# Local attention of a fused four-layer kernel: work regrouped over pairs of steps, and the row maximum split by bank

## The chip, the cores and the metric

One core of one Trainium2 chip runs the whole program. The metric is device time in microseconds of one execution; the time before is the median of three runs, 1665.87 us (1664.88 to 1667.81).

## The reference

Four residual blocks on x of shape 8 x 512 x 256, each fed with a layer-normalised x: (1) a gated recurrence with local attention, (2) a causal attention with a mixture of experts, (3) a retention layer, (4) a SwiGLU with integer weights. The change touches only the local attention of block 1, cut here to what it computes (`recK`, `recV` are the initial 32 rows and the 512 rows of the recurrence, for each of 4 states):

```python
idx = 1 + jnp.arange(t_pad)[:, None] + jnp.arange(L)[None, :]        # L = 32
uk = recK[:, :, idx]
uv = recV[:, :, idx]
Q = jnp.einsum('ntc,hdc->nhtd', Xp, w_Q)                            # 8 heads, d = 64
scores = jnp.einsum('nhtd,netld->nhtel', Q, uk) / jnp.float32(np.sqrt(DK))
probs = jax.nn.softmax(scores.reshape(n, H, t_pad, E * L), axis=-1).reshape(scores.shape)
Y = jnp.einsum('nhtel,netld->nthd', probs, uv).reshape(n, t_pad, H * DV)
return (Y @ w_O)[:, :t]
```

So each token looks at 32 positions of 4 states, 128 keys, in 8 heads, and the result is projected and added to x.

## The kernel before, in words

The program is a row of stages; each stage is a block in which every engine runs its own written-out list of instructions, and semaphores alone tie the lists together. The stage of the change is `window_attention` (from line 614). It starts when the recurrence has left keys and values in `Rec` (keys on partitions 0 to 63, values on 64 to 127, four states side by side), and runs from about 222 us to 574 us of the execution.

The tile of work is a block of 32 tokens, split into two halves (`u`) of 16 tokens by 8 heads, 128 rows each. A half sees 48 positions of 4 states, 192 keys, of which the first and last 16 are partly masked. Two blocks make a *pair* `p`; there are 8 sequences of 8 pairs, 64 pairs in all. In one *step* of its loop TensorE works on several pairs at different depths:

- `scores(p)` (lines 720 and 726): the mask by a small bf16 product, then four products of 64 rows. It fills both banks of `psS`, one for each half `u`, and tells `s_ready`. It may only start when ScalarE has read the last pair out of `psS` (`e_done`), since there is one `psS`.
- VectorE `maxima(p)` (line 846): one reduction over both banks gives the negated maxima `nm`. ScalarE `exponentials(p)` (line 814): four instructions, one for each block and half, each with its sums. VectorE `inverted` (line 850) turns the sums over, GpSimd (line 684) multiplies them in.
- `transposes(p)` (line 738) turns the 128x384 probabilities of each block, VectorE `turned` (line 856) copies them to `PT`.
- `values(p)` (lines 750 and 757) multiplies by V: first full-height products, then half-height ones for the 16 middle positions. ScalarE `turned` (line 823) copies the result to `YT`.
- `project(n, half)` (line 770): two of the four products by `w_O` for 128 tokens; line 861 adds the result to x.
- `make` (lines 701 and 705): during the 8 steps of one sequence the 13 operands of the next are made one at a time through the single bank `psB`: 8 products for Q and 5 groups of turns for V. ScalarE copies each out (lines 800 and 804) before the next may begin (`b_evac`).

The order is written by hand. The table `made_at` numbers the places 0 to 15 of a sequence, two for each step: an even place lies ahead of `scores`, an odd one at the end of the step. `values` lags `scores` by 3 pairs, and both halves of a projection lie between the scores of an even pair and those of the next odd one.

Of the kernel before, what the change touches and what calls it, by code (L numbers as in the profile page):

```python
# [21 lines left out]
ALU = mybir.AluOpType  # L22
ACT = mybir.ActivationFunctionType
AX = mybir.AxisListType

P = 128
NB, T, D = 8, 512, 256
# [586 lines left out]
def window_attention(k, w):  # L614
# [3 lines left out]
    nc, a = k.nc, k.a  # L618
# [3 lines left out]
    EDGE = QUERIES * E0  # L622
    PAIRS = NB * NQ // 2
    IN_T = NQ // 2
    LAG = 5
    NV = (NQ + 1 + 3) // 4

    made_at = {1: ("Q", 0), 2: ("Q", 1), 4: ("V", 0), 5: ("Q", 2), 6: ("Q", 3), 7: ("V", 1), 8: ("V", 2),
               9: ("Q", 4), 10: ("Q", 5), 11: ("V", 3), 12: ("V", 4), 13: ("Q", 6), 14: ("Q", 7)}
    order = [made_at[q] for q in sorted(made_at)]  # L630
    MADE = len(order)
    assert MADE == H0 + NV and QB == L0 == 2 * QUERIES
    scale = 1.0 / 8.0
    with ExitStack() as ctx:
# [3 lines left out]
        V = [k.sb(ctx, f"V{r}", [P, NQ + 1, DK]) for r in range(2)]  # L638
        hidden = k.sb(ctx, "hidden16", [P, 2, 2, EDGE], BF16)
        query = k.sb(ctx, "query16", [P, P], BF16)  # L640
        nm = k.sb(ctx, "nm", [P, 2, 2])
# [3 lines left out]
        PT = [k.sb(ctx, f"PT{x}", [P, 3, P]) for x in range(4)]  # L645
# [3 lines left out]
        psO = k.ps(ctx, "psO", [P, 2, 512])  # L649
        psZ = k.ps(ctx, "psZ", [P, 512])  # L650
        psB = k.ps(ctx, "psB", [P, 512])
        both = psS[:, :, 0:2 * KEYS].rearrange("p u (i c) -> p u i c", i=2)
# [10 lines left out]
        def batches(p):  # L663

            return [(2 * p + i, i, 2 * (p % IN_T) + i) for i in range(2)]
# [22 lines left out]
        def _(pe):  # L688
# [52 lines left out]
            def values(p):  # L741
                pe.wait_ge(p_evac, 2 * p + 2)
                if p >= 1:
                    pe.wait_ge(y_evac, 2 * p)
                of = V[p // IN_T % 2]
                HG = P // 2
                for g, i, q in batches(p):
                    for u in range(2):
                        for hg in range(2):
                            pe.matmul(psO[hg * HG:(hg + 1) * HG, u, i * HG:(i + 1) * HG], of[:, q + u, :],  # L750
                                      PT[g % 4][:, 2 * u, hg * HG:(hg + 1) * HG], start=(i == 0), stop=False,
                                      skip_group_check=True)
                for g, i, q in batches(p):
                    for hg in range(2):
                        for u in range(2):
                            rows = slice(u * HG, (u + 1) * HG)
                            mm = pe.matmul(psO[hg * HG:(hg + 1) * HG, u, i * HG:(i + 1) * HG], of[rows, q + 1 - u, :],
                                           PT[g % 4][rows, 1, hg * HG:(hg + 1) * HG], start=False, stop=(i == 1),
                                           skip_group_check=True)
                mm.then_inc(o_ready, 1)  # L760

            def project(n, half):

                if half == 0:
                    pe.wait_ge(y_evac, 4 * n + 4)
                    if n >= 1:
                        pe.wait_ge(z_added, n)
                u = n % TS
                for c in (2 * half, 2 * half + 1):
                    mm = pe.matmul(psZ[:, 0:D], YT[:, c, u * P:(u + 1) * P], wo[:, c, :], start=(c == 0), stop=(c == 3))  # L770
                if half == 1:
                    mm.then_inc(z_ready, 1)

            for n in range(MADE):
                make(0, n, opening[n % len(opening)], len(opening))
            for p in range(PAIRS + LAG - 1):
                following = p // IN_T + 1
                if 0 <= p - 3 < PAIRS:
                    values(p - 3)
                if p >= LAG and p % 2 == 1:  # L780
                    project((p - LAG) // 2, 1)
                if following < NB and 2 * (p % IN_T) in made_at:
                    make(following, order.index(made_at[2 * (p % IN_T)]))
                if p < PAIRS:
                    scores(p)
                if 0 <= p - 1 < PAIRS:
                    transposes(p - 1)
                if p >= LAG - 1 and p % 2 == 0:
                    project((p - LAG + 1) // 2, 0)
                if following < NB and 2 * (p % IN_T) + 1 in made_at:  # L790
                    make(following, order.index(made_at[2 * (p % IN_T) + 1]))

        @block.scalar
        def _(act):

            def made(t, n, bank=psB):
                what, part = order[n]
                act.wait_ge(b_ready, t * MADE + n + 1)
                if what == "Q":
                    ins = nc.scalar.activation(QT[t % 2][:, :, part, :], bank[:, 0:T // 2].rearrange("d (b t) -> d b t", b=NQ),  # L800
                                               ACT.Copy, scale=scale)
                else:
                    n = min(4, NQ + 1 - 4 * part)
                    ins = nc.scalar.copy(V[t % 2][:, 4 * part:4 * part + n, :],
                                         bank[:, 0:n * P].rearrange("p (n c) -> p n c", c=P)[:, :, DK:P])
                ins.then_inc(b_evac, 1)

            def exponentials(p):
                act.wait_ge(m_ready, p + 1)
                for g, i, _ in batches(p):  # L810
                    if g >= 4:
                        act.wait_ge(p_ready, g - 3)
                    for u in range(2):
                        nc.scalar.activation(probs[:, g % 4, u, :], both[:, u, i, :], ACT.Exp, bias=nm[:, u, i:i + 1],  # L814
                                             accum_out=sums[:, g % 4, u:u + 1]).then_inc(e_done, 1)

            def turned(p):
                act.wait_ge(o_ready, p + 1)
                n = p // 2
                if n >= TS:  # L820
                    act.wait_ge(z_ready, n - TS + 1)
                for _, i, q in batches(p):
                    nc.scalar.copy(YT[:, :, q * QB:(q + 1) * QB].rearrange("p h (u t) -> p h u t", u=2),
                                   psO[:, :, i * P // 2:(i + 1) * P // 2].rearrange("p u (h t) -> p h u t", h=4)).then_inc(y_evac, 1)

            for n in range(MADE):
                made(0, n, opening[n % len(opening)])
            for p in range(PAIRS + 3):
                following = p // IN_T + 1
                if p >= 3:  # L830
                    turned(p - 3)
                if following < NB and 2 * (p % IN_T) in made_at:
                    made(following, order.index(made_at[2 * (p % IN_T)]))
                if p < PAIRS:
                    exponentials(p)
                if following < NB and 2 * (p % IN_T) + 1 in made_at:
                    made(following, order.index(made_at[2 * (p % IN_T) + 1]))

        @block.vector
        def _(dve):  # L840

            def maxima(p):
                dve.wait_ge(s_ready, p + 1)
                if p >= 1:
                    dve.wait_ge(e_done, 4 * p)
                nc.vector.tensor_reduce(nm[:, :, :], both, AX.X, ALU.max, negate=True).then_inc(m_ready, 1)  # L846

            def inverted(g):
                dve.wait_ge(e_done, 2 * g + 2)
                nc.vector.reciprocal(rs[:, g % 4, :], sums[:, g % 4, :]).then_inc(rs_done, 1)  # L850

            def turned(g):
                dve.wait_ge(p_ready, g + 1)
                if g >= 4:
                    dve.wait_ge(o_ready, (g - 4) // 2 + 1)
                nc.vector.tensor_copy(PT[g % 4][:, :, :], psP[g % 2][:, 0:3, :]).then_inc(p_evac, 1)

            def add(n):
                dve.wait_ge(z_ready, n + 1)
                x = k.X[:, n, :]  # L860
                nc.vector.tensor_tensor(x, x, psZ[:, 0:D], ALU.add).then_inc(x_added, 1)
                dve.wait_ge(x_added, n + 1)
                nc.vector.bn_stats(k.BST[:, n, :], x).then_inc(z_added, 1)

            for p in range(PAIRS + LAG - 1):
                if p < PAIRS:
                    maxima(p)
                for i in range(2):
                    if 0 <= p - 1 < PAIRS:
                        turned(2 * p - 2 + i)  # L870
                    if p < PAIRS:
                        inverted(2 * p + i)
                if p >= LAG and p % 2 == 1:
                    add((p - LAG) // 2)


def position_attention(k, expert_w):
# [1662 lines left out]
```

## Time and profile before

| what | value |
|---|---|
| median of the runs | 1665.87 us |
| the profiled execution, its own time | 1666.36 us |
| its span | 1664.2 us |
| TensorE matmul, busy share of the span | 92% |
| TensorE weight loads | 77% |
| VectorE, ScalarE, GpSimd | 56%, 36%, 41% |
| granted TensorE clock, mean | 0.966 of full speed |

The shares are means over stages with different limits, so what a change in one stage is worth is read from that stage's stretch of the trace. "PE" is a matmul and "PEld" the loading of its stationary operand, which runs ahead of it; the starts of the loads give the order and pace of TensorE best, since the ends of matmuls are modelled. A tile such as 128\*64 after the operation's name is the part of the array in use, rows by columns.

### The profile page before, as it was taken

Reading aid. Unit: us, or ns where it says so; the run is one execution under the profiler, and the core shown is the slowest. Engines: PE = TensorE matmul, PEld = TensorE weight load, DVE = VectorE, ACT = ScalarE, POOL = GpSimd, SP = SyncE. Lnnn points to the kernel's source line nnn. Section 1 sums busy time; section 2 is a strip of 40 time slices with the busy share of each in tenths; the row PEclk is TensorE's granted clock in tenths of the full one; section 3 lists DMA queues with packets and bytes.
Section 4 is the critical chain, followed back from the end, with each engine's and each line's share of the span. In section 5 each row is a group of like instructions: output and inputs, shape, how many; then the busy total and the mean of one; then the engine's idle time right before and its main releaser. Section 6 shows DMA issues by size and latency. Waiting matters only on the chain. (4 is left out here: it accounts for less than half of the span.)

```text
span 1664.2 us, 36504 instructions
## 1 busy us (share of the span) xinstructions
PE 1535.7 (92%) x13306; PEld 1273.8 (77%) x13306; DVE 931.5 (56%) x2222; ACT 598.5 (36%) x1806; POOL 683.7 (41%) x818
## 2 busy tenths in 40 slices
PE   8999979999999888788689999997999999999998
PEld 6777756666666646777589999985888888888887
DVE  6545524444445586995755455436565655556552
ACT  2333325444454465445611111112333333333331
POOL 3222213323333287993243333316445454544431
PEclk9999979999999989889689999999999999999999
DMA  7667621111110001021513222211000000000000
GB/s 197 125 130 123 114 47 28 28 28 28 28 28 1 18 1 51 23 77 55 186 60 125 73 71 71 75 53 33 21 29 22 25 28 19 28 19 28 23 8 14
DMA packets 91849, 89.02 MB, mean 53 GB/s; under 512 B 11760, under 2 KB 81520, under 8 KB 90960
## 3 DMA queue, kind: packets, MB, share of 16 engines
q1 hardware_dynamic: 70608, 53.96, 13.9%
q0 software_dynamic: 6480, 17.70, 3.8%
q10 hardware_dynamic: 14640, 15.72, 2.7%
q8 instruction: 79, 1.29, 0.3%
q14 instruction: 42, 0.34, 0.1%
HBM read 43.57 MB, written 22.02 MB: 39 GB/s over the span
## 5 line engine op out<-in xcount | busy, mean ns | idle before, releaser
L684 POOL TENSOR_TENSOR probs<-probs,rs 128x384 f32<-128x384 f32 x128 | 104.5, 827 | 235.0 <-DVE rs L850 234.9
L2054 PE MATMUL n_psS<-f_XT,wgu 128*128 128x128 f32 x1536 | 182.2, 275 | 0.9 <-ACT f_XT L2174 0.8
L2054 PEld LDWEIGHTS n_psS<-f_XT,wgu 128*128 128x128 f32 x1536 | 176.6, 192 | 1.7 <-ACT f_XT L2174 1.6
L814 ACT ACTIVATE probs<-psS,nm 128x192 f32<-128x192 f32 x256 | 104.3, 419 | 103.5 <-DVE nm L846 103.5
L1712 POOL DMA_INDIRECT XE<-token_rows,held x71 | 71.2, 1003 | 161.4 <-PE e_psX L1731 145.4
L846 DVE TENSOR_REDUCE nm<-psS 128x4 f32<-128x768 f32 x64 | 61.3, 958 | 132.7 <-PE psS L726 131.1
L1741 PE MATMUL e_psH<-e_XT,e_W 128*128 128x128 f32 x1136 | 133.0, 275 | 0.8 <-DVE e_W L1813 0.8
L1741 PEld LDWEIGHTS e_psH<-e_XT,e_W 128*128 128x128 f32 x1136 | 129.8, 192 | 1.0 <-DVE e_W L1813 1.0
L1751 PE MATMUL e_psY<-w_experts,e_HT 128*128 x568 | 128.4, 379 | 0.0
L457 PE MATMUL psKV<-wkv,XT 128*128 128x384 f32 (+1 forms) x384 | 120.5, 464 | 0.8 <-ACT XT L507 0.8
L1782 ACT ACTIVATE e_HT<-e_psH 128x512 f32<-128x512 f32 x71 | 42.3, 597 | 215.3 <-PE e_psH L1741 215.3
L1751 PEld LDWEIGHTS e_psY<-w_experts,e_HT 128*128 128x128 f32 x568 | 105.2, 190 | 12.9
L1813 DVE COPY e_W<-w_experts 128x1024 f32 x71 | 72.2, 1026 | 58.6 <-PE e_psH L1741 56.8
L2274 POOL TENSOR_TENSOR n_inv<-n_var,n_mhalves 128x16 f32<-128x16 f32 x32 | 95.8, 2993 | 20.1 <-DVE n_var L2396 20.0
L984 POOL TENSOR_TENSOR prodS<-w_experts 128x256 f32<-128x256 f32 x112 | 86.9, 806 | 28.2 <-ACT w_experts L1157 21.1
L457 PEld LDWEIGHTS psKV<-wkv,XT 128*128 128x128 f32 x384 | 71.4, 193 | 34.4 <-ACT XT L507 1.7
L2333 DVE TENSOR_TENSOR n_ST<-n_psS,causal 128x512 f32<-128x512 f32 x128 | 79.5, 683 | 23.1 <-PE n_psS L2013 23.1
L411 POOL TENSOR_TENSOR GB<-own,KD 128x512 f32<-128x512 f32 x32 | 34.1, 1065 | 140.9 <-DMA KD<-KV 140.9
L2124 PE MATMUL n_psQK<-wd,f_HT 128*128 128x256 f32 x384 | 88.4, 380 | 1.8 <-DVE f_HT L2354 1.3
L989 POOL TENSOR_TENSOR prodV<-a_PR,w_experts 128x256 f32<-128x256 f32 x112 | 74.8, 696 | 24.5 <-issue 22.5
L2124 PEld LDWEIGHTS n_psQK<-wd,f_HT 128*128 128x128 f32 x384 | 72.7, 190 | 12.0 <-DVE f_HT L2354 2.2
L466 PE MATMUL psC<-GB,KD 128*128 128x64 f32 x512 | 66.5, 287 | 8.5 <-POOL GB L411 8.5
(291 smaller groups left out, 3368.3 us busy)
## 6 DMA issues: line engine op xcount, KB each, us to landing
KD<-KV SPq DMA_DIRECT2D x256, 66.0 KB, 2.5
expert_out<-YE ACTq DMA_DIRECT2D x35, 256.0 KB, 2.2
w_experts<-in_w ACTq DMA_DIRECT2D x10, 512.0 KB, 4.2
K<-Rec SPq DMA_DIRECT2D x8, 544.0 KB, 6.3
X<-in_x SPq DMA_DIRECT2D x8, 512.0 KB, 7.1
x_turned<-XT SPq DMA_DIRECT2D x32, 128.0 KB, 2.3
XS<-x_turned SPq DMA_DIRECT2D x8, 512.0 KB, 4.7
token_rows<-o_XN SPq DMA_DIRECT2D x32, 128.0 KB, 1.7
```

The costliest lines, as they stand in the source:

```text
L457: mm = pe.matmul(psKV[n][:, 0:last - h0 * P], XT[:, c.u, h, :], wkv[:, h, h0 * P:last], start=(h == 0), stop=(h == KC - 1))
L684: nc.gpsimd.tensor_tensor(probs[:, g % 4, :, :], probs[:, g % 4, :, :], bc(rs[:, g % 4, :].unsqueeze(2), [P, 2, KEYS]), ALU.mult).then_inc ...
L814: nc.scalar.activation(probs[:, g % 4, u, :], both[:, u, i, :], ACT.Exp, bias=nm[:, u, i:i + 1], accum_out=sums[:, g % 4, u:u + 1]).then_i ...
L984: return eng.tensor_tensor(fwd(dst), q, bc(kk, [P, NKV, QG, HD]), ALU.mult)
L989: return eng.tensor_tensor(fwd(dst), bc(p, [P, NKV, QG, HD]), bc(v, [P, NKV, QG, HD]), ALU.mult)
L1741: mm = pe.matmul(psH[g % 2][j][:, m, :], W1[:, j, kc, m * P:(m + 1) * P], XT[:, g % 2, kc, j * P:(j + 1) * P], start=(m == 0 and kc == 0), ...
L1751: mm = pe.matmul(psY[g % 2][:, j, :], HT[:, g % 2, j, m, :], w2[:, m * D:(m + 1) * D], start=(j == 0 and m == 0), stop=(j == tiles(g)[-1] ...
L1813: nc.vector.tensor_copy(W1[:, j, :, :].rearrange("p k n -> p (k n)"), w[:, bass.ds(expert(g * 2 + j), 1), 0:KC * FE].rearrange("p a n -> p ...
L2054: mm = pe.matmul(bank[:, m * P:(m + 1) * P], wgu[:, h, f:f + P], FT[:, h, :], start=(m == 0 and h == 0), stop=(m == HALF - 1 and h == KC - ...
L2124: mm = pe.matmul(psY, HT[:, m, :], wd[:, m, :], start=(m == 0), stop=(m == M - 1))
L2274: nc.gpsimd.tensor_tensor(inv[:, :], var[:, :], mhalves[:, :], ALU.pow).then_inc(inverse_done, 1)
L2333: nc.vector.tensor_tensor(ST[:, r, :, :, :].rearrange("p c a t -> p (c a) t"), psS[r][:, :].rearrange("p (n t) -> p n t", t=P), bc(causal[ ...
```

## The change

The work is the same; the lists are written in another order, and one VectorE instruction is cut in two.

1. Each step of TensorE now holds scores, at most one early product for the next sequence, transposes, half a projection, values, and at most one late product. `values` lags `scores` by 2 pairs instead of 3. The tables `early` and `late` replace `made_at`: the groups for V stand behind `scores`, the products for Q (but the second) at the end of the step.
2. In `values` the half-height products come first, the full-height ones after them.
3. The maximum is taken in two instructions, one for each bank; the exponentials go bank by bank, each two behind their own maximum. The sums of a block are now complete with the third (first block) or fourth (second block) exponential.

```diff
-    made_at = {1: ("Q", 0), 2: ("Q", 1), 4: ("V", 0), 5: ("Q", 2), 6: ("Q", 3), 7: ("V", 1), 8: ("V", 2),
+    early = {1: ("Q", 1), 2: ("V", 0), 3: ("V", 1), 4: ("V", 2), 5: ("V", 3), 6: ("V", 4)}
+    late = {0: ("Q", 0), 1: ("Q", 2), 2: ("Q", 3), 3: ("Q", 4), 4: ("Q", 5), 5: ("Q", 6), 6: ("Q", 7)}
...
                 for g, i, q in batches(p):
-                    for u in range(2):
-                        for hg in range(2):
-                            pe.matmul(psO[hg * HG:(hg + 1) * HG, u, i * HG:(i + 1) * HG], of[:, q + u, :],
-                                      PT[g % 4][:, 2 * u, hg * HG:(hg + 1) * HG], start=(i == 0), stop=False,
-                                      skip_group_check=True)
-                for g, i, q in batches(p):
                     for hg in range(2):
                         for u in range(2):
                             rows = slice(u * HG, (u + 1) * HG)
-                            mm = pe.matmul(psO[hg * HG:(hg + 1) * HG, u, i * HG:(i + 1) * HG], of[rows, q + 1 - u, :],
-                                           PT[g % 4][rows, 1, hg * HG:(hg + 1) * HG], start=False, stop=(i == 1),
+                            pe.matmul(psO[hg * HG:(hg + 1) * HG, u, i * HG:(i + 1) * HG], of[rows, q + 1 - u, :],
+                                      PT[g % 4][rows, 1, hg * HG:(hg + 1) * HG], start=(i == 0), stop=False,
+                                      skip_group_check=True)
+                for g, i, q in batches(p):
+                    for u in range(2):
+                        for hg in range(2):
+                            mm = pe.matmul(psO[hg * HG:(hg + 1) * HG, u, i * HG:(i + 1) * HG], of[:, q + u, :],
+                                           PT[g % 4][:, 2 * u, hg * HG:(hg + 1) * HG], start=False, stop=(i == 1),
                                            skip_group_check=True)
...
-            for p in range(PAIRS + LAG - 1):
-                following = p // IN_T + 1
-                if 0 <= p - 3 < PAIRS:
-                    values(p - 3)
-                if p >= LAG and p % 2 == 1:
-                    project((p - LAG) // 2, 1)
-                if following < NB and 2 * (p % IN_T) in made_at:
-                    make(following, order.index(made_at[2 * (p % IN_T)]))
+            for p in range(PAIRS + 4):
+                following, at = p // IN_T + 1, p % IN_T
                 if p < PAIRS:
                     scores(p)
-                if 0 <= p - 1 < PAIRS:
+                if following < NB and at in early:
+                    make(following, order.index(early[at]))
+                if 1 <= p <= PAIRS:
                     transposes(p - 1)
-                if p >= LAG - 1 and p % 2 == 0:
-                    project((p - LAG + 1) // 2, 0)
-                if following < NB and 2 * (p % IN_T) + 1 in made_at:
-                    make(following, order.index(made_at[2 * (p % IN_T) + 1]))
+                if p >= 4:
+                    project(p // 2 - 2, p % 2)
+                if 2 <= p < PAIRS + 2:
+                    values(p - 2)
+                if following < NB and at in late:
+                    make(following, order.index(late[at]))
...
             def exponentials(p):
-                act.wait_ge(m_ready, p + 1)
-                for g, i, _ in batches(p):
-                    if g >= 4:
-                        act.wait_ge(p_ready, g - 3)
-                    for u in range(2):
+                if p >= 2:
+                    act.wait_ge(p_ready, 2 * p - 2)
+                for u in range(2):
+                    act.wait_ge(m_ready, 2 * p + u + 1)
+                    for g, i, _ in batches(p):
                         nc.scalar.activation(probs[:, g % 4, u, :], both[:, u, i, :], ACT.Exp, bias=nm[:, u, i:i + 1],
                                              accum_out=sums[:, g % 4, u:u + 1]).then_inc(e_done, 1)
...
-                nc.vector.tensor_reduce(nm[:, :, :], both, AX.X, ALU.max, negate=True).then_inc(m_ready, 1)
+                for u in range(2):
+                    nc.vector.tensor_reduce(nm[:, u, :], both[:, u, :, :], AX.X, ALU.max, negate=True).then_inc(m_ready, 1)
 
             def inverted(g):
-                dve.wait_ge(e_done, 2 * g + 2)
+                dve.wait_ge(e_done, g // 2 * 4 + g % 2 + 3)
```

ScalarE's loop follows the same two tables: the copy of an early product stands ahead of the exponentials, that of a late one behind them.

Three places in the lists. The first is TensorE before, in a step of an even pair and the start of the next, from the transposes (`psP`) on; `psZ` is the projection, `psB` the operand for the next sequence, `psO` the values:

```order
L738 MATMUL psP<-ident,probs 128x128 x6
L770 MATMUL psZ<-wo,YT 128x256 x2
L701 MATMUL psB<-XS,wq 64x256 x4
L750 MATMUL psO<-PT,V 64x64 x8
L757 MATMUL psO<-PT,V 64x64 x8
L770 MATMUL psZ<-wo,YT 128x256 x2
L701 MATMUL psB<-XS,wq 64x256 x4
L720 MATMUL psS<-hidden,query 128x2x2x64 x2
```

Both halves of the projection and two products for Q stand between one pair's scores and the next's; the following step has neither.

The second is TensorE after, a step of the same sequence, from the early product to the next scores:

```order
L704 MATMUL psB<-ident,Rec 128x128 x4
L737 MATMUL psP<-ident,probs 128x128 x6
L769 MATMUL psZ<-wo,YT 128x256 x2
L750 MATMUL psO<-PT,V 64x64 x8
L756 MATMUL psO<-PT,V 64x64 x8
L700 MATMUL psB<-XS,wq 64x256 x4
L719 MATMUL psS<-hidden,query 128x2x2x64 x2
```

One half of the projection has moved to each step, a group for V lies ahead of the transposes, and the full-height values (now line 756) lie directly ahead of a product for Q.

The third is ScalarE, before, around two pairs' exponentials (`probs`):

```order
L814 ACTIVATE probs,sums<-psS,nm 128x192 x4
L804 COPY V<-psB 128x256
L823 COPY YT<-psO 128x4x32 x2
L804 COPY V<-psB 128x64
L814 ACTIVATE probs,sums<-psS,nm 128x192 x4
L800 ACTIVATE QT<-psB 128x16x16
L823 COPY YT<-psO 128x4x32 x2
L800 ACTIVATE QT<-psB 128x16x16
```

Here TensorE makes the copied groups for V at the end of a step or ahead of the scores, and the copies lie behind one pair's exponentials. ScalarE after, at the same part of a sequence:

```order
L801 COPY V<-psB 128x256
L811 ACTIVATE probs,sums<-psS,nm 128x192 x4
L797 ACTIVATE QT<-psB 128x16x16
L820 COPY YT<-psO 128x4x32 x2
L801 COPY V<-psB 128x64
L811 ACTIVATE probs,sums<-psS,nm 128x192 x4
```

As many copies lie between two pairs' exponentials as before; the one directly ahead of them is now that of a group that TensorE makes behind the same pair's scores.

## Rows read from the trace of the kernel before

**Rows 1.** Busy us (instructions) by stretch: PE, PEld, DVE, ACT, POOL; PEclk, DMA, GB/s.

```profile
235.00:560.00 325.00, 294.97 (x3765) 215.91 (x3767) 160.76 (x371) 161.89 (x717) 102.83 (x126) 1.00 0.09 23
...
1200.00:1400.00 200.00, 200.00 (x1925) 172.59 (x1924) 117.25 (x292) 65.31 (x175) 97.95 (x98) 1.00 0.08 24
```

**Rows 2.** All instructions of line 720: duration min/median/max ns, first and last start.

```profile
L720 PE MATMUL psS<-hidden,query x128: 266/279/280, 235.0 to 559.9; 64*128 64x256 bf16 x128
```

**Rows 3.** Waits, 235 to 560 us: engine, line, releaser, total us, times, longest.

```profile
PE psS L720 <- ACT probs L814: 14.8, 17, 1.6
...
PE psB L705 <- ACT V L804: 11.6, 14, 0.8
```

**Rows 4.** Timeline, weight loads of TensorE: start us, us, engine, line, operation.

```profile
403.80 0.64 PEld L738 LDWEIGHTS psP<-ident,probs 128*128 128x128 f32 x6 [0.23 <-issue]
404.41 0.73 PEld L770 LDWEIGHTS psZ<-wo,YT 128*128 128x128 f32 x4
405.47 0.63 PEld L701 LDWEIGHTS psB<-XS,wq 128*64 128x64 f32 x8 [0.33 <-issue]
406.17 0.71 PEld L750 LDWEIGHTS psO<-PT,V 128*64 128x64 f32 x16
406.95 0.32 PEld L757 LDWEIGHTS psO<-PT,V 64*64 64x64 f32 x16
407.34 0.73 PEld L770 LDWEIGHTS psZ<-wo,YT 128*128 128x128 f32 x4
408.40 0.63 PEld L701 LDWEIGHTS psB<-XS,wq 128*64 128x64 f32 x8 [0.33 <-issue]
409.42 0.10 PEld L720 LDWEIGHTS psS<-hidden,query 64*128 64x128 bf16 x2 [0.39 <-issue]
...
410.28 0.64 PEld L738 LDWEIGHTS psP<-ident,probs 128*128 128x128 f32 x6 [0.22 <-issue]
411.09 0.55 PEld L750 LDWEIGHTS psO<-PT,V 128*64 128x64 f32 x16 [0.17 <-issue]
```

**Rows 5.** Timeline, weight loads around a group of value turns.

```profile
389.80 0.47 PEld L705 LDWEIGHTS psB<-ident,Rec 128*128 128x128 f32 x4
...
390.44 0.55 PEld L750 LDWEIGHTS psO<-PT,V 128*64 128x64 f32 x16 [0.17 <-issue]
```

**Rows 6.** Timeline, the chain of one short step.

```profile
551.50 0.10 PEld L720 LDWEIGHTS psS<-hidden,query 64*128 64x128 bf16 x2 [0.33 <-issue]
...
552.49 0.96 DVE L846 TENSOR_REDUCE nm<-psS 128x4 f32<-128x768 f32 x1 [1.69 <-PE psS L726]
...
553.48 0.42 ACT L814 ACTIVATE probs<-psS,nm 128x192 f32<-128x192 f32 x1 [2.47 <-DVE nm L846]
...
554.42 0.17 DVE L850 RECIPROCAL rs<-sums 128x2 f32<-128x2 f32 x1 [0.52 <-ACT probs L814]
...
554.67 1.63 POOL L684 TENSOR_TENSOR probs<-probs,rs 128x384 f32<-128x384 f32 x2 [2.97 <-DVE rs L850]
...
554.99 0.21 ACT L814 ACTIVATION_READ_ACCUMULATOR probs<-psS,nm 128x1 f32 x1
...
555.25 0.10 PEld L720 LDWEIGHTS psS<-hidden,query 64*128 64x128 bf16 x2 [1.14 <-ACT probs L814]
```

**Rows 7.** Groups by line, 235 to 560 us: busy us, mean ns, idle before.

```profile
L846 DVE TENSOR_REDUCE nm<-psS 128x4 f32<-128x768 f32 x63 | 60.3, 957 | 131.0 <-PE psS L726 129.4
...
L856 DVE COPY PT<-psP 128x384 f32<-128x384 f32 x124 | 68.2, 550 | 0.3 <-PE psO L757 0.3
```

**Rows 8.** Timeline, from the first weight load of a product to its copy.

```profile
381.26 0.42 PEld L705 LDWEIGHTS psB<-ident,Rec 128*128 128x128 f32 x4 [0.97 <-ACT V L804]
...
381.95 0.37 ACT L804 COPY V<-psB 128x256 f32<-128x256 f32 x1 [0.41 <-PE psB L705]
...
387.31 0.63 PEld L701 LDWEIGHTS psB<-XS,wq 128*64 128x64 f32 x8 [0.33 <-issue]
...
388.45 0.38 ACT L800 ACTIVATE QT<-psB 128x256 f32<-128x256 f32 x1 [1.62 <-PE psB L701]
```

More of the change, by code:

```diff
@@ L624, in window_attention @@
     IN_T = NQ // 2
-    LAG = 5
     NV = (NQ + 1 + 3) // 4
-    made_at = {1: ("Q", 0), 2: ("Q", 1), 4: ("V", 0), 5: ("Q", 2), 6: ("Q", 3), 7: ("V", 1), 8: ("V", 2),
-               9: ("Q", 4), 10: ("Q", 5), 11: ("V", 3), 12: ("V", 4), 13: ("Q", 6), 14: ("Q", 7)}
-    order = [made_at[q] for q in sorted(made_at)]
+    early = {1: ("Q", 1), 2: ("V", 0), 3: ("V", 1), 4: ("V", 2), 5: ("V", 3), 6: ("V", 4)}
+    late = {0: ("Q", 0), 1: ("Q", 2), 2: ("Q", 3), 3: ("Q", 4), 4: ("Q", 5), 5: ("Q", 6), 6: ("Q", 7)}
+    order = [at[w] for w in range(IN_T) for at in (early, late) if w in at]
     MADE = len(order)
@@ L828, in _ @@
             for p in range(PAIRS + 3):
-                following = p // IN_T + 1
+                following, at = p // IN_T + 1, p % IN_T
                 if p >= 3:
                     turned(p - 3)
-                if following < NB and 2 * (p % IN_T) in made_at:
-                    made(following, order.index(made_at[2 * (p % IN_T)]))
+                if following < NB and at in early:
+                    made(following, order.index(early[at]))
                 if p < PAIRS:
                     exponentials(p)
-                if following < NB and 2 * (p % IN_T) + 1 in made_at:
-                    made(following, order.index(made_at[2 * (p % IN_T) + 1]))
+                if following < NB and at in late:
+                    made(following, order.index(late[at]))
         @block.vector
@@ L863, in add @@
                 nc.vector.bn_stats(k.BST[:, n, :], x).then_inc(z_added, 1)
-            for p in range(PAIRS + LAG - 1):
+            for p in range(PAIRS + 4):
                 if p < PAIRS:
@@ L868, in _ @@
                 for i in range(2):
-                    if 0 <= p - 1 < PAIRS:
+                    if 1 <= p <= PAIRS:
                         turned(2 * p - 2 + i)
@@ L872, in _ @@
                         inverted(2 * p + i)
-                if p >= LAG and p % 2 == 1:
-                    add((p - LAG) // 2)
+                if p >= 5 and p % 2 == 1:
+                    add((p - 5) // 2)
 def position_attention(k, expert_w):
```

## The prediction, made before the changed kernel was run

> **What bounds the kernel now.** I read the stretches first, then the waits inside the one that the change touches, then the timeline of single steps. The stage runs 64 steps, whose first scores start at 235.0 us and last at 559.9 [rows 2] (two instructions of line 720 to a step): 324.9 us for 63 steps, 5.16 us each. TensorE's matmuls are busy 295.0 of 325.0 us there, VectorE, ScalarE and GpSimd half or less, at full granted clock [rows 1]. The reader is to see two kinds of step. In a long one [rows 4] TensorE waits for nobody: from one transposes (403.80) to the next (410.28) is 6.48 us, back to back. In a short one [rows 6] it runs dry: scores start at 551.50, the next at 555.25, with 1.14 us of idle charged to ScalarE. The waits say the same in sum [rows 3]: 14.8 us at the scores for the exponentials, 11.6 us at a second V group for the copy of the first. Long and short alternate because both projection halves and most Q products fall between an even pair's scores and the next. So the stage is bound by TensorE's list in one step and by the chain scores, maximum, exponentials in the next.
>
> **The pieces of TensorE.** From start to start of their loads [rows 4]: scores 0.86 (409.42 to 410.28); transposes 0.61 ahead of the projection, but 0.81 ahead of the values, which use another tile shape; half a projection 1.06; a Q product 1.02 ahead of the scores, and Q with the full-height values, same shape, 1.48 for both (405.47 to 406.95); half-height values 0.39. So a change of tile shape costs 0.81 - 0.61 = 0.20, and full-height values alone 1.48 - 1.02 = 0.46, or 0.66 with a change behind them. A V group takes 0.64 with a change behind it [rows 5], 0.44 without; the group of the sixth place has one turn of four, 0.11.
>
> **The chain.** In rows 6: scores start, 0.99, the maximum 0.96, then 0.03 and four exponentials in 1.72 (553.48 to 555.20), then 0.05: 3.75 us. After, the first maximum reads 384 columns instead of 768. Its cost is bounded by the whole (0.957) and half of it (0.48); I take 0.55, the PSUM copy of 384 columns [rows 7]. The second half ends at most 0.55 later, ahead of the third exponential, which is 0.8 behind the first. The chain is 0.99 + 0.55 + 0.03 + 1.72 + 0.05 = 3.34 us, 0.41 shorter; VectorE does 0.14 more, beside other work.
>
> **The new steps**, with TensorE never waiting; all hold scores, transposes, half a projection and values, 0.86 + 0.61 + 1.06 + 0.39 = 2.92 ahead of the full-height part:
> - place 0, late Q: 2.92 + 1.48 = 4.40
> - place 1, two Q: 4.40 + 1.02 = 5.42
> - places 2 to 5, V and Q: 4.40 + 0.44 = 4.84, four times
> - place 6, the short V: 4.51
> - place 7, no product: 2.92 + 0.66 = 3.58
>
> Sum 37.27 us. Does anything wait? Where V is made, ScalarE's copy stands ahead of the exponentials. A copy starts 0.69 behind a V group's first load and 1.14 behind a Q's [rows 8]. So in a V step the copy starts at 0.86 + 0.69 = 1.55 and ends at 1.93, behind the first maximum (1.54): the exponentials begin at about 1.95 and end at 3.67, 1.2 us before the next scores at 4.84. At place 1 it is 0.86 + 1.14 + 0.38 = 2.38, end 4.1 against 5.42. `psB` must be free for the early product at 0.86: the late Q started 1.02 ahead of the scores, its copy starts at 0.12 and ends at 0.50. The two copies to `YT` follow, about 1.0, ahead of the exponentials, and the projection wants them at 1.5 or later. VectorE is in the same order as before; the add and statistics fall at the end of odd steps.
>
> GpSimd is the one thing late. Its first instruction now waits for the third exponential instead of the second. In rows 6 the reciprocal begins at 554.42, GpSimd 0.25 later, 1.63 for both. Third exponential at 3.29 - 0.41 = 2.88, reciprocal 2.91, GpSimd 3.16 to 4.79, seen at 4.85 from the scores' start. The second block's transposes come 1.17 into the next step. After a step of 4.4 or more this is covered; after place 7 (3.58) it lacks 0.1, so a sequence takes 37.4. In the last sequence, which makes nothing, the step settles where step = (4.85 - step) + 2.42 (half the transposes, projection, values): 3.63.
>
> **The sum.** Seven sequences 7 x 37.4 = 261.8; seven steps of the last, 25.4; the first four steps lack projections (4 x 1.06) and two of them values, partly replaced by waits for the first tokens and exponentials: -2, between 0 and -4. Together 285.2 against 324.9: -39.7. The opening makes the same 13 products with Q and V alternating, ten changes of shape instead of six, 4 x 0.20, say +1 (0 to 2). The tail behind the last scores waits for the same GpSimd pass as before: 0. That is -38.7 on the profiled execution's 1666.36, so 1627.7, and since it stands 0.5 above the median of the runs, 1627 us.
>
> Unseen are the changes 128x128 to 64x64 (projection to half-height values) and 64x64 to 128x64, one each a step. At nothing each would save 63 x 0.2 = 12.6, both 25; at twice the seen price they cost as much. I take 0.20, the step of rows 4 at which half-height values are followed by the projection having much the same length.
>
> Counting the other way: idle of 26.4 us goes [rows 3], and a sequence has 33 changes of shape instead of 43, 10 x 0.20 x 7 = 14.0, together 40.
>
> TensorE idles only 325.0 - 295.0 = 30.0 us in the stage [rows 1], yet I forecast 39 back; the rest is time in which the array empties between shapes while rows still count it busy. The Trainium skill, Perfetto Trace Analysis, section Identifying the Most-Contended Engine, says that matmul busy share is a poor measure of headroom, since pipelined matmuls look otherwise in a trace, and that the share of weight loads should be used: here 215.9 of 325. By that rule 30.0 is no cap; if the busy row were right, it would be, and the time 1666.4 - 30 + 1 = 1637, which I put among the rivals.
>
> **The rivals.**
> - *Smaller gain (12%).* The idle of 30.0 is the cap, or one of the two unseen changes costs double: 1637 to 1640. For it: neither change occurs in the rows. Against it: every change that does costs much the same.
> - *The chain still holds the steps with V (5%).* The copy ahead of the exponentials comes late, scores wait as now, and only the 14.0 of saved changes remains: 1652. It needs ScalarE 1.2 us later than rows 8 give.
> - *Larger gain (5%).* The unseen changes overlap: 1627 - 12.6 = 1614 or less.
> - *Slower (4%).* The ring through the single `psB`: late Q (1.14 to its copy, 0.40), V (0.69, 0.30), exponentials 1.77, then TensorE up to the next late Q, 3.8 us: 8.1 us for two steps, where TensorE alone needs 9.7. It would decide above 9.7 and lose above 10.3, 1.1 us more at each of its two copies; at 10.5 a pair of steps the stage takes 331 us, 1672. ScalarE is busy 162 of 325 us, which speaks against such delays.
>
> That the clock gives way to denser work I hold unlikely: from 1200 to 1400 us TensorE is busy throughout at full clock [rows 1].
>
> **Chances.** The forecast, 1618 to 1635, holds 74%. Range 1618 to 1645: it takes in the smaller gain, and leaves out the rest. What a measurement can tell from no change is 0.2%, 3.3 us. Faster 94%, the same 2%, slower 4%.
>
> **What would show it.** Steps of about 4.4, 5.4, 4.8 (four), 4.5 and 3.6 us; no wait left at the scores for exponentials nor at a V group for a copy; maxima of about 0.55 us, 128 of them; the stage's matmuls busy nearly all the time at clock 1.0; small waits of the transposes for GpSimd in the last sequence. Half-height values longer than 0.39, or projections longer than 1.06, would show the unseen changes to cost more. A row of scores waiting for ScalarE would show the chain wrong.

## The result, and the profile after

The changed kernel took 1627.62 us (median of 4 runs, 1622.41 to 1629.18) against 1666.64 us before on the same chip: a ratio of 0.9761, 95% interval 0.9737 to 0.9785. The forecast was 1627. The profiled execution took 1627.85 us with a span of 1625.7, so 38.5 us less span than before. Where they went, from the starts of rows in both traces:

| stretch | before | after | difference |
|---|---|---|---|
| span's start to the first product for Q | 222.52 | 224.60 | +2.1 |
| to the first scores (the opening) | 12.52 | 13.36 | +0.8 |
| to the last scores (63 steps) | 324.82 | 284.77 | -40.05 |
| to the next stage's first product (the tail) | 14.95 | 13.43 | -1.5 |
| to the span's end | 1089.4 | 1089.6 | +0.2 |

Nearly all of it lies in the 63 steps. The view of line 720 before [rows 2] is line 719 now; first and last start are its last two numbers:

```profile
L719 PE MATMUL psS<-hidden,query x128: 279/280/280, 238.0 to 522.7; 64*128 64x256 bf16 x128
```

The stretch, in the columns of [rows 1]:

```profile
238.00:523.00 285.00, 281.96 (x3761) 208.01 (x3763) 159.46 (x434) 159.07 (x716) 100.72 (x126) 1.00 0.10 27
```

TensorE's matmuls are busy for all but 3.0 us, at full clock, 2.6 of which are one wait for tokens at the start. The busy time itself fell from 295.0 to 282.0 us with the same products in it but one half of a projection (3765 and 3761 instructions), so the gain of 40 us is larger than the 30.0 us of idle that there were. The Trainium skill, Perfetto Trace Analysis, section Identifying the Most-Contended Engine, holds the busy share of matmuls to be a poor measure of headroom; this trace agrees.

The waits of TensorE in the stage [rows 3]:

```profile
PEld psS L719 <- issue: 17.7, 46, 0.4
...
PEld psO L750 <- DVE PT L854: 9.0, 27, 0.3
...
PEld psP L737 <- POOL probs L683: 2.1, 11, 0.3
PEld psS L719 <- ACT probs L811: 1.7, 4, 0.7
...
PE psS L719 <- ACT probs L811: 0.3, 1, 0.3
```

The 14.8 us at the scores are 0.3, and of the 11.6 us at a V group nothing is left. What stands in their place is GpSimd ahead of the transposes, 2.1 us in 11 waits. The rows with "issue" are no waits for another engine: they are gaps at a change of tile shape. So are the 9.0 us put down to VectorE's copy `PT`: a gap there is 0.33 us long in all 27 cases, as in the step below, where no engine is named.

One step with a V group and a product for Q, weight loads of TensorE in order of time [rows 4, 5]:

```profile
400.36 0.42 PEld L704 LDWEIGHTS psB<-ident,Rec 128*128 128x128 f32 x4 [0.23 <-issue]
400.75 0.69 PEld L737 LDWEIGHTS psP<-ident,probs 128*128 128x128 f32 x6
401.40 0.73 PEld L769 LDWEIGHTS psZ<-wo,YT 128*128 128x128 f32 x4
402.47 0.32 PEld L750 LDWEIGHTS psO<-PT,V 64*64 64x64 f32 x16 [0.33 <-issue]
402.86 0.55 PEld L756 LDWEIGHTS psO<-PT,V 128*64 128x64 f32 x16
403.32 0.64 PEld L700 LDWEIGHTS psB<-XS,wq 128*64 128x64 f32 x8
404.34 0.10 PEld L719 LDWEIGHTS psS<-hidden,query 64*128 64x128 bf16 x2 [0.39 <-issue]
...
405.21 0.42 PEld L704 LDWEIGHTS psB<-ident,Rec 128*128 128x128 f32 x4 [0.23 <-issue]
```

From V group to V group it is 4.85 us, and nothing in it waits for another engine. From start to start the projection ahead of the half-height values takes 1.07, these 0.39, the full-height values 0.46, the product 1.02: the two changes of shape that no row of before had shown cost no more than those that were seen.

The chain, in a step of the last sequence [rows 6] (the maximum's two instructions stand in one row, x2):

```profile
518.89 0.10 PEld L719 LDWEIGHTS psS<-hidden,query 64*128 64x128 bf16 x2 [0.21 <-ACT probs L811]
...
519.88 1.02 DVE L844 TENSOR_REDUCE nm<-psS 128x2 f32<-128x384 f32 x2
...
520.53 0.42 ACT L811 ACTIVATE probs<-psS,nm 128x192 f32<-128x192 f32 x1 [1.23 <-DVE nm L844]
...
522.04 0.21 ACT L811 ACTIVATION_READ_ACCUMULATOR probs<-psS,nm 128x1 f32 x1
```

and the group of the maxima [rows 7]:

```profile
L844 DVE TENSOR_REDUCE nm<-psS 128x2 f32<-128x384 f32 x126 | 64.4, 552 | 95.5 <-PE psS L725 95.0
```

Half a maximum takes 0.552 us, and the exponentials start 0.65 behind the start of the first one, where the prediction had 0.58. Scores to exponentials is 1.64 and not 2.0 as before, and the whole chain is 1.64 + 1.72 + 0.05 = 3.41 us (the 0.05 from [rows 6]).

### The profile page after: what moved, and what is told of

The parts are those of the page before. It is cut to its first block and busy times, and to the rows that moved or that the text cites. A ratio compares the mean times of both kernels' runs of the same rounds, so it can differ in the third digit from the quotient of the medians.

```text
span 1625.7 us, 36568 instructions
## 1 busy us (share of the span) xinstructions
PE 1524.5 (94%) x13306; PEld 1266.7 (78%) x13306; DVE 927.9 (57%) x2286; ACT 595.6 (37%) x1806; POOL 682.0 (42%) x818
## 5 line engine op out<-in xcount | busy, mean ns | idle before, releaser
L844 DVE TENSOR_REDUCE nm<-psS 128x2 f32<-128x384 f32 x128 | 65.4, 552 | 96.6 <-PE psS L725 96.1
```

## The steps of one sequence, in all kernels

The main measure of the experiments is the length of the eight steps of a sequence, between the starts of the scores' first loads (the fourth sequence of each trace; the others are the same to 0.05 us but for the first, the last and one step of e1). The whole time of runs of one kernel differs by up to 11 us (e7: 1625.20 to 1635.85), these steps by hundredths.

| kernel | 0 | 1 | 2 | 3 | 4 | 5 | 6 | 7 | sum |
|---|---|---|---|---|---|---|---|---|---|
| before | 6.51 | 3.76 | 6.48 | 4.60 | 6.49 | 4.27 | 6.49 | 3.81 | 42.41 |
| after | 4.57 | 5.42 | 4.85 | 4.85 | 4.85 | 4.84 | 4.52 | 3.55 | 37.45 |
| e1: before + split maximum | 6.71 | 3.41 | 6.78 | 4.27 | 6.48 | 3.93 | 6.49 | 3.48 | 41.55 |
| e2: after, one maximum | 4.44 | 5.42 | 4.85 | 4.85 | 4.85 | 4.85 | 4.51 | 3.82 | 37.59 |
| e3: after, old order of values | 4.72 | 5.57 | 5.00 | 5.00 | 4.99 | 5.00 | 4.67 | 3.54 | 38.49 |
| e4: after, projection halves together | 5.50 | 4.56 | 5.71 | 3.98 | 5.72 | 3.98 | 5.38 | 3.47 | 38.30 |
| e5: after, Q early and V late | 4.41 | 5.15 | 5.14 | 5.15 | 5.15 | 4.82 | 4.56 | 4.56 | 38.94 |
| e6: after, half-height values last | 4.57 | 5.43 | 4.84 | 4.85 | 4.85 | 4.84 | 4.52 | 3.55 | 37.45 |
| e7: after + two extra copies | 4.58 | 5.42 | 4.85 | 4.85 | 4.85 | 4.84 | 4.52 | 3.55 | 37.46 |
| e8: after + four extra copies | 4.57 | 5.43 | 5.68 | 5.68 | 5.68 | 5.69 | 4.70 | 3.55 | 40.98 |
| e9: after, values of two pairs together | 3.55 | 6.12 | 3.99 | 5.55 | 3.99 | 5.55 | 3.66 | 4.29 | 36.70 |

## The experiments

The theory: wherever a step's list on TensorE is longer than the chain from scores to exponentials, the list sets the pace, products and changes of tile shape added up; the chain counts only in a step whose list is shorter. The rival: the chain sets the pace, and the gain came from cutting it by the split maximum. A third view was that the even spread of the projection is all of it.

### The split maximum alone, and the order alone

e1 puts the third part of the change into the kernel before:

```diff
-                nc.vector.tensor_reduce(nm[:, :, :], both, AX.X, ALU.max, negate=True).then_inc(m_ready, 1)
+                for u in range(2):
+                    nc.vector.tensor_reduce(nm[:, u, :], both[:, u, :, :], AX.X, ALU.max, negate=True).then_inc(m_ready, 1)
```

with the loop of the exponentials and the wait of the reciprocals that go with it.

> The order of before, with the maximum and the exponentials of after. Theory (TensorE's list sets the pace wherever it is longer than the chain): the chain of a short step falls by 0.41 us, but the two short steps of 3.75 and 3.81 us give most of it back, since GpSimd's second pass is seen 4.85 us behind the scores and the next transposes then wait some 0.3 us for it; the two with V keep it. About 1.0 us a sequence, 7 to 8 us in all: 1659. Rival (the chain set the pace, so its cut is where the gain came from): half of the gain or more, below 1650.

1662.03 us, ratio 0.9969 (0.9954 to 0.9983). A sequence fell by 0.86 us (expected 1.0), and the 63 steps by 4.7, from 324.8 to 320.2, where 7 to 8 were expected: the first sequence gained nothing and the last grew by 0.3. The table shows the giving back: the short steps 1 and 7 lose 0.35 and 0.33 us, and the long steps behind them grow by 0.30 (place 2) and 0.20 (place 0). The waits of e1 name the cause:

```profile
PE psS L720 <- ACT probs L814: 8.7, 11, 1.2
PEld psP L738 <- POOL probs L684: 8.4, 34, 0.3
PE psB L705 <- ACT V L804: 7.1, 14, 0.8
```

The transposes wait 8.4 us for GpSimd, where it was 0.2 us before; the scores still wait 8.7 us for exponentials. A chain that is cut ends in a wait for the next thing that was hidden behind it.

e2 is the other half: the order of after with these lines undone.

> The order of after, with the one maximum and the exponentials of before. Theory: only a step without a product is shorter than the chain of 3.75 us, so place 7 of a sequence grows from 3.54 to 3.75 and the last seven steps to 3.75, while place 0 loses its wait for GpSimd (4.57 to 4.40): within 2 us of after, 1627 to 1630. Rival (the cut of the chain brought the gain): 1640 or more.

1632.42 us, ratio 0.9798 (0.9775 to 0.9821). That is 2 us above the expected range, but the interval overlaps that of after. In its trace the 63 steps take 286.5 us against 284.8, and the span of the profiled execution, the fastest of the four, is 1625.6 against 1625.7. Place 7 is 3.82 (the chain's 3.75 was expected), place 0 is 4.44 without the wait for GpSimd (4.40 was expected). So the new order brings nearly all; by the steps the split is worth 1.7 us with it. The rival falls: on its own the split does little, and without it the gain stays. The lag of 2 pairs instead of 3 is in every run of the new order; what it does alone is not shown.

### The shapes

e3 puts the full-height values first again; the half-height ones follow, and end the group.

```diff
                 for g, i, q in batches(p):
+                    for u in range(2):
+                        for hg in range(2):
+                            pe.matmul(psO[hg * HG:(hg + 1) * HG, u, i * HG:(i + 1) * HG], of[:, q + u, :],
+                                      PT[g % 4][:, 2 * u, hg * HG:(hg + 1) * HG], start=(i == 0), stop=False,
+                                      skip_group_check=True)
+                for g, i, q in batches(p):
                     for hg in range(2):
                         for u in range(2):
...
```

> After, but the full-height values first and the half-height ones behind them, as before. Theory: values and the late product for Q no longer share a shape, so each of the 49 steps with a late product has one change of shape more, 0.16 to 0.20 us: 8 to 10 us above after, 1636, and each such step 5.0 instead of 4.85. Rival (a change of shape is hidden while TensorE's array works, and only waits count): same as after.

1634.01 us, ratio 0.9804 (0.9781 to 0.9826). Every step with a late product is 0.15 us longer, 1.04 us a sequence for seven changes of shape, and place 7, which has none, is the same. Its weight loads show where:

```profile
404.38 0.55 PEld L749 LDWEIGHTS psO<-PT,V 128*64 128x64 f32 x16 [0.33 <-issue]
405.00 0.32 PEld L756 LDWEIGHTS psO<-PT,V 64*64 64x64 f32 x16
405.39 0.63 PEld L700 LDWEIGHTS psB<-XS,wq 128*64 128x64 f32 x8
406.40 0.10 PEld L719 LDWEIGHTS psS<-hidden,query 64*128 64x128 bf16 x2 [0.38 <-issue]
```

The full-height values take 0.62 ahead of another shape, and took 0.46 ahead of the same one.

e5 has the products for Q behind the scores and the groups for V at the end of the step, with 11 more changes of shape in a sequence.

```diff
-    early = {1: ("Q", 1), 2: ("V", 0), 3: ("V", 1), 4: ("V", 2), 5: ("V", 3), 6: ("V", 4)}
-    late = {0: ("Q", 0), 1: ("Q", 2), 2: ("Q", 3), 3: ("Q", 4), 4: ("Q", 5), 5: ("Q", 6), 6: ("Q", 7)}
+    early = {1: ("Q", 1), 2: ("Q", 2), 3: ("Q", 3), 4: ("Q", 4), 5: ("Q", 5), 6: ("Q", 6), 7: ("Q", 7)}
+    late = {0: ("Q", 0), 1: ("V", 0), 2: ("V", 1), 3: ("V", 2), 4: ("V", 3), 5: ("V", 4)}
```

> After, but the products for Q early (behind the scores) and the groups for V late: the same work in each step but one, 11 more changes of shape in a sequence. Theory: the exponentials now wait for the copy of a product for Q and end 4.1 us behind the scores, still covered by steps of 4.6 us or more; only the changes cost, 2.0 us a sequence, 14 us in all: about 1641, steps of 5.2 us with both. Rival (ScalarE's copy ahead of the exponentials binds): a wait of the scores for the exponentials appears, and the time is 1650 or more.

1637.83 us, ratio 0.9821 (0.9787 to 0.9854). A sequence is 1.49 us longer; with the 0.16 that place 0 gained, since place 7 is no longer short, 1.65 for 11 changes, again 0.15 each. The expected 2.0 priced them at 0.20. The scores waited for exponentials once, 1.1 us, in the whole stage, so ScalarE's longer copy did not bind.

e6 splits the values: full-height, late product, half-height, then the scores.

```diff
...
                 if following < NB and at in late:
                     make(following, order.index(late[at]))
+                if 2 <= p < PAIRS + 2:
+                    halves(p - 2)
```

> After, but in a step the order is full-height values, late product for Q, half-height values, then the next scores. Theory (a change from 64*64 to 64*128 costs what the other changes do): as many changes as after, the same steps of 4.85, within 2 us of after. Rival (the array need not empty where the number of rows stays 64): 0.2 us less in each of 63 steps, 12 us below after, 1615.

1625.11 us, ratio 0.9747 (0.9714 to 0.9781); the 63 steps take 284.81 against 284.77.

```profile
402.66 0.32 PEld L760 LDWEIGHTS psO<-PT,V 64*64 64x64 f32 x16 [0.39 <-issue]
403.06 0.10 PEld L719 LDWEIGHTS psS<-hidden,query 64*128 64x128 bf16 x2
```

The half-height values take 0.40 ahead of the scores, and took 0.39 ahead of the full-height values: from 64\*64 to 64\*128 costs as much as to 128\*64. The Trainium skill, TensorEngine Tiling (Array Packing), Tiling Modes, says that a change of the tiling mode, not of the tile alone, drains TensorE: by that rule there was nothing to win, and this trace agrees, with 0.15 us as the price that e3 and e5 give.

### How much of it is the even spread

e4 puts both projection halves into the even step.

```diff
-                if p >= 4:
-                    project(p // 2 - 2, p % 2)
+                if p >= 4 and p % 2 == 0:
+                    project(p // 2 - 2, 0)
+                    project(p // 2 - 2, 1)
```

> After, but both halves of a projection in the even step. TensorE's list as a whole is the same. Theory: an odd step with a product is still longer than the chain, so only place 7 and the odd steps of the last sequence, which fall to 2.7 us of list, stretch to the chain's 3.34, and the next transposes wait 0.3 us for GpSimd: 9 us above after, 1636. Rival (the even spread is what the gain rests on): most of the gain is gone, 1650 or more.

1636.95 us, ratio 0.9831 (0.9803 to 0.9859). A sequence is 0.85 us longer, as expected; long and short steps are back (5.7 and 4.0), and that costs nothing as long as the short one holds more than the chain. Only place 7 does not: 3.47 instead of the 2.7 us of its list, and the next step waits for GpSimd. The waits of the 63 steps show it, 11 of them at the scores: seven behind a place 7, three in the last sequence and one in the first:

```profile
PE psS L719 <- ACT probs L812: 7.8, 11, 0.9
```

In the last sequence, which makes nothing, the steps alternate 4.7 and 3.4, near the chain's 3.41. The 63 steps take 9.5 us more than after, and 9 were expected. So evenness is a means: what counts is that no step's list is shorter than the chain.

### How long the chain may get

e7 and e8 lengthen the chain by work for ScalarE that nobody reads, at four places of seven sequences: two copies in e7, four in e8.

```diff
...
+                if p < PAIRS - IN_T and 2 <= at <= 5:
+                    for n in range(2):
+                        nc.scalar.copy(spare[:, p % 2 * 4 + n, :], wq[:, 0, :])
                 if p < PAIRS:
                     exponentials(p)
```

> After, with two extra copies of 512 elements on ScalarE ahead of the exponentials at places 2 to 5 of seven sequences (28 steps), their output unused. Theory: they take about 1.1 us, the exponentials end at about 4.7 us behind the scores, still ahead of the next scores at 4.85: 0 to 3 us above after. Rival (the chain is the pace): 28 x 1.1 = 31 us above after.

> The same with four extra copies, about 2.2 us. Theory: 1.2 us are covered and the rest shows, 28 x 0.9 = 25 us above after, 1653, with the scores of those steps waiting for the exponentials. Rival (ScalarE has more slack than the rows give): less than 10 us.

e7: 1630.02 us, ratio 0.9771 (0.9727 to 0.9815), steps to the hundredth those of after in six of the seven sequences, though 28 x 1.14 = 32 us of work were put in the chain. The exception speaks for the theory too: in the first sequence, where places 2 and 3 hold no projection yet and their list takes 3.98 us, they rose to 4.65, the length of the chain with the copies in it (0.05 and the 4.59 from scores to the end of the last exponential in a later step). e8: 1652.33 us, ratio 0.9907 (0.9875 to 0.9939), the four steps 0.83 us longer and place 6 another 0.18; 28 x 0.83 + 7 x 0.18 = 24.5 us, and 1.7 more, since places 2 and 3 of the first sequence grew by 1.70 each. ScalarE in e8, in one such step whose scores started 5.68 us ahead of the last row:

```profile
410.26 0.37 ACT L802 COPY V<-psB 128x256 f32<-128x256 f32 x1 [0.73 <-PE psB L705]
410.53 2.18 ACT L834 COPY spare<-wq 128x512 f32<-128x512 f32 x4
...
412.61 0.42 ACT L812 ACTIVATE probs<-psS,nm 128x192 f32<-128x192 f32 x1
...
414.11 0.22 ACT L812 ACTIVATION_READ_ACCUMULATOR probs<-psS,nm 128x1 f32 x1
...
414.38 0.10 PEld L720 LDWEIGHTS psS<-hidden,query 64*128 64x128 bf16 x2 [1.22 <-ACT probs L812]
```

The scores follow the last exponential by 0.05, and TensorE idles. The cover is 2.08 (four copies, start to start) less 0.83, 1.25 us; the prediction had said 1.2.

### A further version

With the list as the bound, fewer changes of shape are what is left. e9 multiplies the values of two pairs together in the odd steps; `psO` has room for both, `PT` gets six buffers instead of four.

```diff
...
-                if 2 <= p < PAIRS + 2:
-                    values(p - 2)
+                if p % 2 == 1 and 3 <= p < SINGLE + 2:
+                    values([p - 3, p - 2])
+                if SINGLE + 2 <= p < PAIRS + 2:
+                    values([p - 2])
...
```

> After, but in the first seven sequences the values of two pairs are multiplied together in the odd steps (half-height of both, then full-height of both), so that an even step has two changes of shape less and an odd one the same number. Theory (shape changes and the wait for GpSimd are what is left): the eight steps of a sequence take 3.6, 6.1, 4.0, 5.5, 4.0, 5.5, 3.65 and 4.2 us, 36.5 against 37.5 after, since the wait at place 0 goes too: 7 us below after, about 1620. Rival (the shorter even steps fall under the chain of scores, copy and exponentials, 3.7 us): no gain, or slower than after.

> The changed kernel itself, on the same chip as the one before it: 63 steps in 284.8 us, 1622 to 1629 us.

e9: 1622.07 us, ratio 0.9740 (0.9722 to 0.9758); after again: 1624.58 us, ratio 0.9753 (0.9735 to 0.9772). The steps do what was expected within 0.1 us each, 36.70 against 37.45. Counted from the lists, though, an even step has one change of shape less and not two, since the product for Q still follows a projection of another shape: four changes a sequence at 0.15 and the wait of 0.17 at place 0 make the 0.75 us. The 63 steps take 282.6 us against 286.6 in the trace of after again, both with a second step of 5.6 us (of which below). That is 4.0 us less where 7 were expected: the first sequence gained nothing (36.15 against 36.13), and 0.8 of the missing part is one step of 4.54 us where the last sequence goes back to single pairs. In the whole time the two kernels' intervals overlap: that e9 is faster is shown by its steps, not by its time.

## Why the prediction was right, and where it was off

- **What bounds the kernel.** Right. Long steps bound by TensorE's list, short ones by the chain; e2, e4, e7 and e8 show it from four sides.
- **The pieces.** Right: no step of after in the sequences between the first and the last differs by more than 0.04 us from the sum of its pieces (place 0 with its wait was put at 4.53 and is 4.57). The two changes of shape that had not been seen cost what the others cost, by the lengths of the rows around them.
- **The price of one change of shape** was put at 0.20 us, from one pair of rows. e3 and e5 give 0.15. The sum rested on it in small terms only (the V group's 0.44, the full-height values at place 7, the opening), since its other pieces were taken with the change inside. The second way of counting did rest on it: 10 x 0.15 x 7 = 10.5 and not 14.0, so 36.9 with the idle of 26.4, against the 40.05 measured. That it had come to 40 was luck. By the rows the gain is 27.0 us less idle and 13.0 us less busy time, of which the changes account for 10.5 and the half projection for about 1. The expectation of e5 was too high for the same reason.
- **The chain** was put at 3.34 us and is 3.41: the exponentials start 0.10 behind the end of the first maximum where 0.03 had been taken from the undivided one. Nothing hung on it in after.
- **"No wait left at the scores"** was nearly so: 0.3 us at the product, 1.7 at its load.
- **GpSimd as the one thing late** was right: a wait at place 0 and in the last sequence, 2.1 us. That the last sequence settles at 3.63 a step was not: its steps alternate between 3.70 and 3.55 and end with 3.69 and 3.84, in all 25.7 us where 25.4 had been put.
- **The 63 steps** were put at 285.2 us and took 284.77.
- **The first four steps** were put at -2 and gave -3.1 (4.57, 4.04, 3.99, 3.98 against 4.57, 5.42, 4.85, 4.85).
- **The opening** was put at +1 and is +0.8. It is no test of the price: the opening of before, the same list, took 12.52 us in one trace and 11.85 in that of e1.
- **The tail** was put at 0 and is -1.5. This step failed. GpSimd's pass does end as late as before: the last transposes start 4.86 us behind the last scores before, and 4.90 after. But TensorE idles less ahead of them, and its clock stays up. Before, the last stretch:

```profile
560.00:574.00 14.00, 11.18 (x134) 8.18 (x132) 5.52 (x13) 2.91 (x14) 1.69 (x3) 0.88 0.00 0
```

and after:

```profile
523.00:536.00 13.00, 10.37 (x138) 7.66 (x134) 5.75 (x14) 3.30 (x16) 2.35 (x3) 1.00 0.01 1
```

The granted clock is 0.88 before, partly 1.2 GHz, and 1.00 after, all 2.4 GHz. Before, TensorE stood 1.3 and 0.3 us for GpSimd ahead of the last transposes, and from 564.7 to 568.6 us its clock was 0.56; after, it stood 0.5 and 0.2. The same half projection, values and next half projection's start are 3.59 us apart before (565.02 to 568.61) and 2.07 after (527.91 to 529.98): that is the whole 1.5.
- **The total** was closer than its parts deserve: the stages ahead of this one, which the change does not touch, ended 2.1 us later in the trace of after than in that of before, and that made up for the tail. That part is luck.

## What to carry to other kernels

Write down the list of the busiest engine for each step, and the chain that must return before the next step may begin; move work between steps until no list is shorter than the chain, and stop there, since more evenness brings nothing. Then count the changes of tile shape in the list: put products of one shape side by side; here each change saved was worth 0.15 us. Cutting the chain pays only where it is the longer of the two, and then only down to the next thing hidden behind it.

## What had not been expected

TensorE's clock after a wait is not the same in every execution. At the start of the stage TensorE waits 2.6 to 2.9 us for the first tokens of the next sequence. After, this stretch follows:

```profile
238.00:242.00 4.00, 1.38 (x15) 1.03 (x17) 1.35 (x4) 1.72 (x8) 0.86 (x2) 1.00 0.37 131
242.00:246.00 4.00, 4.00 (x38) 2.40 (x34) 1.58 (x3) 1.85 (x9) 0.74 (x1) 1.00 0.00 0
```

and in the second trace of the same kernel:

```profile
234.00:238.00 4.00, 1.17 (x14) 0.81 (x14) 1.35 (x4) 1.72 (x8) 1.11 (x2) 1.00 0.39 131
238.00:242.00 4.00, 4.00 (x25) 2.04 (x21) 1.02 (x2) 0.38 (x1) 0.50 (x1) 0.57 0.00 0
```

The wait lies in the first row of each. Behind it the clock was 1.00 in the one and 0.57 in the other, and the second step took 4.04 and 5.62 us: 1.6 us between two executions of one program. In the ten traces of the new order that second step took 4.04 or 4.05 us five times and 5.30 to 5.67 five times. The length of the wait does not decide it alone: 2.72 us lay ahead of a fast step (e5) and 2.66 ahead of a slow one (e7). What does is open. The untouched stage ahead differs as well: in the twelve traces the first product for Q, which follows it, starts between 220.2 and 224.6 us. That is why steps, and not whole times, told the close cases apart.
